# Gating folded into the second projection's weights, with tokens on the output's partitions

### Which function is being tuned?

```python
h = _layernorm(x, axis=-1) * (1 + ca) + sa          # per sequence rows sa, ca, ga, sb, cb, gb
# inside _L0_attn_ref: linear attention, then an MLP
x = x + attn
h = _layer_norm(x, ln2_w, ln2_b)
h = jax.nn.gelu(_linear(h, f1_w, f1_b), approximate=False)
x = x + _linear(h, f2_w, f2_b)
# back outside
x = x + ga * _L0_attn_ref(h, ...)
h = _layernorm(x, axis=-1) * (1 + cb) + sb
x = x + gb * _L0_ffn_ref(h, ...)                    # mixture of 16 experts, top 4
```

### What was edited?

The second product takes each 128-token tile of gf as the stationary operand, so tokens come out on partitions. Its moving operand f2g is the weight times the gate row of the sequence, which GpSimd makes every other step, and the gated bias gf2b is added to the input block xb by VectorE (a_xb). y2 and its transposes go. The cast h2_h moves from VectorE to ScalarE; gate_rows and the first a_X move to other places in VectorE's order. In the first pass the first norm of step 1 goes from ScalarE and GpSimd to VectorE, the normalisation u1 from VectorE to ScalarE between the gelus, and the split of the first weight between the attention tiles.

```diff
+        f2g = sb("f2g", [P, 2, 2, FC, P])
+        f2b_row = sb("f2b_row", [P, D])
+        gf2b = sb("gf2b", [P, 2, 2, D])
...
+                if c is None:
+                    load_x(xb, xb_in, s)
...
             def a_f2(s, i):
                 q, j = i // FC, i % FC
                 pe.wait_ge(gelu_done, 2 * FC * s + i + 1)
-                pe.matmul(psR[:, q, :], f2[:, j, :], gf[:, i % GF, :], start=(j == 0), stop=(j == FC - 1)).then_inc(f2_ps, 1)
-
-            def a_y2T(s, q):
-                pe.wait_ge(y2_ready, 2 * s + q + 1)
+                if j == 0:
+                    pe.wait_ge(f2g_ready, 2 * (s // 2) + q + 1)
                 for t in range(TILES):
-                    last = pe.transpose(psR[:, q, t * P:(t + 1) * P], y2[:, q, t * P:(t + 1) * P], ident[:, :])
-                last.then_inc(y2T_ps, 1)
+                    cols = slice(t * P, (t + 1) * P)
+                    last = pe.matmul(psR[:, q, cols], gf[:, i % GF, cols], f2g[:, s // 2 % 2, q, j, :],
+                                     start=(j == 0 and t == 0), stop=(j == FC - 1 and t == TILES - 1))
+                last.then_inc(f2_ps, 1)
...
-                            if c is None and i == 2 * FC - 1:
-                                a_y2T(s, 0)
...
                     if s is not None and n == 7:
-                        if c is not None:
-                            a_y2T(s, 0)
-                        else:
+                        if c is None:
                             p_transpose(p, 0)
-                        a_y2T(s, 1)
-                        if c is None:
                             p_transpose(p, 1)
                             p_qk(p, 0)
...
-            def m_norm(m, q):
-                act.wait_ge(shift_done["x"], m + 1)
-                normalise(u, xa, "x", q).then_inc(u_ready, 1)
...
+            def p_norm_tiles(p, first):
+
+                act.wait_ge(shift_done["h"], p + 1)
+                act.wait_ge(kT_ready, 2 * p)
+                act.wait_ge(qT_ready, 2 * p)
+                for k in (first, first + 1):
+                    last = act.activation(u1[:, k // TILES, k % TILES, :], h[:, k // TILES, k % TILES, :], ACT.Identity,
+                                          scale=rstd["h"][:, k:k + 1], bias=shift["h"][:, k:k + 1])
+                if first % TILES:
+                    last.then_inc(u1_ready, 1)
...
-            def a_y2(s, q):
-                act.wait_ge(f2_ps, 2 * FC * s + FC * q + FC)
-                if s == 0:
-                    act.wait_ge(s_weights, 3)
-                b = seq(s, q)
-                act.activation(y2[:, q, :], psR[:, q, :], ACT.Identity, scale=modc[:, GA, bass.ds(b, 1)],
-                               bias=gaf2b[:, bass.ds(b, 1)]).then_inc(y2_ready, 1)
...
+            def a_h2hi(s, q):
+                act.wait_ge(h2_ready, 2 * s + q + 1)
+                act.activation(h2_h[:, q, :], h2T[:, q, :], ACT.Copy).then_inc(h2hi, 1)
...
-                            if i == (6 if c is not None else 5):
-                                a_y2(s, 0)
+                            if c is None and i in (3, 4, 6, 7):
+                                p_norm_tiles(p, 2 * (3, 4, 6, 7).index(i))
                         if c is not None:
                             c_silu(c, n)
-                        a_y2(s, 1)
...
                     if s is not None and n == 12:
+                        if c is None:
+                            a_h2hi(s, 0)
                         a_tanh(s)
+                        if c is not None:
+                            a_h2hi(s, 0)
+                    if c is not None and n == (2 if c == LAST else 1):
+                        a_h2hi(c, 1)
...
-            def m_scale(m, q):
-                pool.wait_ge(u_ready, 2 * m + q)
-                pool.tensor_tensor(u[:, q, :, :], u[:, q, :, :], modrow(ROW_CA, m, q), ALU.mult).then_inc(u_scaled, 1)
-
-            def m_shift(m, q):
-                pool.wait_ge(u_scaled, 2 * (m - 1) + q + 1)
-                pool.tensor_tensor(h[:, q, :, :], u[:, q, :, :], modrow(ROW_SA, m, q), ALU.add).then_inc(h_ready, 1)
...
+            def a_f2g(s, q):
+
+                rows = modr[:, ROW_GA, seq(s, q), :]
+                pool.wait_ge(s_modr, NSEQ // 2 + 1 + s // 2)
+                if s:
+                    pool.wait_ge(f2_ps, 2 * FC * (s - 2))
+                pool.tensor_tensor(f2g[:, s // 2 % 2, q, :, :], f2[:, :, :], wide(rows, FC), ALU.mult).then_inc(f2g_ready, 1)
+                pool.tensor_tensor(gf2b[:, s // 2 % 2, q, :], f2b_row[:, :], rows, ALU.mult).then_inc(gf2b_ready, 1)
+
             def a_mix(s, q):
 
                 pool.wait_ge(x1_gated, 2 * s + q + 1)
-                pool.wait_ge(xb_in[q], 16 * s + 16)
+                pool.wait_ge(xb_ready, 2 * s + q + 1)
...
-                m_scale(1, q)
-                m_shift(1, q)
+                a_f2g(0, q)
...
-                            p_hb(s, p, 0)
-                            p_hb(s, p, 1)
-                            inv_std("h", 1)
-                        if s % 2 == 0:
-                            pool.wait_ge(s_modr, NSEQ // 2 + 1 + s // 2)
                         a_gate_x1(s, 0)
                         a_mix(s, 0)
                         a_gate_x1(s, 1)
                         a_mix(s, 1)
                         if c is None:
+                            inv_std("h", 1)
+                            p_hb(s, p, 0)
+                            p_hb(s, p, 1)
                             inv_std("x", m)
+                    if s and s % 2 == 0 and n in (2, 3):
+                        a_f2g(s, n - 2)
...
+            def a_xb(s, q):
+                dve.wait_ge(xb_in[q], 16 * s + 16)
+                dve.wait_ge(gf2b_ready, 2 * (s // 2) + q + 1)
+                dve.tensor_tensor(xb[:, q, :, :], xb[:, q, :, :], wide(gf2b[:, s // 2 % 2, q, :]), ALU.add).then_inc(xb_ready, 1)
+
             def a_X(s, q):
-                dve.wait_ge(y2T_ps, 2 * s + q + 1)
+                dve.wait_ge(f2_ps, 2 * FC * s + FC * q + FC)
                 dve.wait_ge(xg_ready, 2 * s + q + 1)
...
-            gates, gate_signs = modc[:, GA:GB + 1:GB - GA, :], rank[:, 0:2 * NSEQ].rearrange("p (j b) -> p j b", j=2)
-            sign_of(gates, gate_signs)
-            chain(clamp(gates, gate_signs))
-            dve.tensor_scalar(gaf2b[:, :], modc[:, GA, :], vecs[:, F2B:F2B + 1], None, ALU.mult)
+            sign_of(modc[:, GB, :], rank[:, 0:NSEQ])
+            chain(clamp(modc[:, GB, :], rank[:, 0:NSEQ]))
...
-            def split_f1():
-
-                chain(dve.tensor_scalar(raw_f1[:, 0, :], raw_f1[:, 0, :], vecs[:, LN2W:LN2W + 1], None, ALU.mult))
-                split(f1_h[:, :, :].rearrange("p a b -> p (a b)"), f1_l[:, :, :].rearrange("p a b -> p (a b)"),
-                      raw_f1[:, 0, :]).then_inc(s_weights, 1)
+            def split_f1(part):
+
+                hi, lo = f1_h[:, :, :].rearrange("p a b -> p (a b)"), f1_l[:, :, :].rearrange("p a b -> p (a b)")
+                if part == 0:
+                    chain(dve.tensor_scalar(raw_f1[:, 0, :], raw_f1[:, 0, :], vecs[:, LN2W:LN2W + 1], None, ALU.mult))
+                elif part == 1:
+                    chain(dve.tensor_copy(hi, raw_f1[:, 0, :]))
+                else:
+                    dve.tensor_tensor(lo, raw_f1[:, 0, :], hi.bitcast(F32), ALU.subtract).then_inc(s_weights, 1)
...
                 for n in range(2 * ALLU + 2):
                     if n == MLP_SLOT and s is not None:
+                        a_xb(s, 0)
+                        a_xb(s, 1)
                         if c is None:
+                            for q in range(2):
+                                m_h(p, q)
                             p_stats(p, 0)
                             p_stats(p, 1)
                         if m is not None:
@@ -1330,7 +1338,10 @@
                             if c is not None:
                                 aggregate("x", m)
                                 m_u(m)
-                                m_h(m, 0)
+                        if c is not None and c % 2 == 0 and s < LAST:
+                            gate_rows(c // 2 + 1)
+                        if c is not None and m is not None:
+                            m_h(m, 0)
                     links = list(range(*route_slots.get(n, (0, 0)))) if s is not None else []
                     if n == 2 * ALLU - 1:
                         while len(links) > 1:
@@ -1361,15 +1372,12 @@
                         a_x1stats(s, n)
                         if n == TILES - 1:
                             aggregate("x1", s)
+                        if n < TILES - 1 and c is None:
+                            split_f1(n)
                         if n == TILES - 1 and c is None:
-                            split_f1()
+                            m_u(p)
                     if c is None and n == MLP_SLOT:
-                        dve.wait_ge(rstd_done["h"], p + 1)
-                        for q in range(2):
```

(46 more changed lines are left out.)

### Where does the old version spend its time?

The page is one execution under the profiler, slowest core; times in us unless marked ns, Lnnn a source line. Parts: engine busy times, 40 slices in busy tenths (PEclk is TensorE's granted clock), DMA queues, the critical chain, the costliest instruction groups (busy, mean ns, idle before and its releaser), DMA issues.

```text
span 697.1 us, 9361 instructions
## 1 busy us (share of the span) xinstructions
PE 634.1 (91%) x2952; PEld 447.2 (64%) x2952; DVE 558.9 (80%) x1653; ACT 375.3 (54%) x638; POOL 352.1 (51%) x351
## 2 busy tenths in 40 slices
PE   6749799899999999899999999989999998998986
PEld 4536566566766667576766767666666765676765
DVE  7889869899889988889789988889765977178644
ACT  3545446554576356554476555654566543564543
POOL 2497135555465444645466354744455434354543
PEclk9779789999999999999999999999999998999999
DMA  7021100000300030000300020000200010000100
GB/s 240 25 61 35 57 1 0 1 15 6 103 0 1 15 108 0 0 2 16 107 0 1 16 91 17 0 2 16 77 0 1 16 52 26 0 1 15 46 5 27
DMA packets 29649, 20.92 MB, mean 30 GB/s; under 512 B 2144, under 2 KB 27680, under 8 KB 29600
## 3 DMA queue, kind: packets, MB, share of 16 engines
q1 hardware_dynamic: 29600, 20.33, 9.3%
HBM read 11.93 MB, written 4.19 MB: 23 GB/s over the span
## 4 chain that ended last, share of the span: by engine, by line
PE 42%; DVE 37%; issue 8%; POOL 7%; ACT 3%; DVEq 0%; POOLq 0%
PE psAB L334 5%; DVE un L992 5%; PE psAB L336 4%; PE psAB L335 4%; DVE h L1025 4%; DVE hid L1218 4%; DVE gu L1209 3%; PE psCY L334 3%; PE psR L434 3%; PE psCY L534 3%; PE psCY L336 2%; PE psCY L335 2%; PE psR L363 2%; PE psR L472 2%; DVE st_x L981 2%
## 5 line engine op out<-in xcount | busy, mean ns | idle before, releaser
L906 POOL TENSOR_TENSOR hid_l<-hid,hid_h 128x512 fp32r<-128x512 f32 x143 | 186.0, 1303 | 234.9 <-ACT hid_h L771 234.4
L764 ACT ACTIVATE g<-psAB 128x512 f32<-128x512 f32 x128 | 76.0, 594 | 109.4 <-PE psAB L336 108.4
L1209 DVE TENSOR_TENSOR gu<-psAB,g 128x512 f32<-128x512 f32 x128 | 87.7, 685 | 57.9 <-ACT g L764 43.1
L771 ACT ACTIVATE hid_h<-hid 128x512 fp32r<-128x512 f32 (+1 forms) x144 | 90.4, 628 | 69.9 <-DVE hid L1218 62.7
L334 PE MATMUL psAB<-h_h,w_h 128*128 128x512 f32 x256 | 114.5, 447 | 1.3 <-DVE gu L1209 1.2
L336 PE MATMUL psAB<-h_l,w_h 128*128 128x512 f32 x256 | 102.6, 401 | 0.0
L335 PE MATMUL psAB<-h_h,w_l 128*128 128x512 f32 x256 | 102.5, 400 | 0.0
L1218 DVE TENSOR_TENSOR hid<-psCY,gu 128x512 f32<-128x512 f32 x128 | 87.6, 685 | 8.2 <-PE psCY L534 6.2
L334 PE MATMUL psCY<-hid_h,w_h 128*128 128x512 f32 (+1 forms) x144 | 61.3, 426 | 10.6 <-POOL hid_l L906 10.0
L334 PEld LDWEIGHTS psAB<-h_h,w_h 128*128 128x128 f32 x256 | 49.1, 192 | 25.2 <-DVE gu L1209 7.5
L534 PE MATMUL psCY<-combT,sel 128*128 128x512 f32 x128 | 58.1, 454 | 7.0 <-DVE hid L1218 4.8
(11 more groups left out here) (238 smaller groups left out, 1255.6 us busy)
## 6 DMA issues: line engine op xcount, KB each, us to landing
xa<-in_x SPq DMA_DIRECT2D x16, 256.0 KB, 3.8
xb<-in_x SPq DMA_DIRECT2D x16, 256.0 KB, 4.3
Xo<-X SPq DMA_DIRECT2D x8, 512.0 KB, 3.2
out<-o SPq DMA_DIRECT2D x16, 256.0 KB, 2.3
X<-in_w1T SPq DMA_DIRECT2D x1, 512.0 KB, 4.8
Xo<-in_w3T SPq DMA_DIRECT2D x1, 512.0 KB, 5.6
gu<-in_w2T SPq DMA_DIRECT2D x1, 512.0 KB, 6.3
y<-in_sel SPq DMA_DIRECT2D x1, 512.0 KB, 5.4
```

Source lines behind the costliest of these rows:

```text
L764: act.activation(g[:, n % 2, :], psA[:, :], ACT.Silu).then_inc(silu_done, 1)
L771: act.activation(hid_h[rows, n % 3, :], hid[rows, n % 3, :], ACT.Copy).then_inc(hid_hi, 1)
L906: pool.tensor_tensor(hid_l[:, n % 3, :], hid[:, n % 3, :], hid_h[:, n % 3, :].bitcast(F32), ALU.subtract).then_inc(hid_lo, 1)
L1209: dve.tensor_tensor(gu[:, n % 2, :], psB[:, :], g[:, n % 2, :], ALU.mult).then_inc(gu_ready, 1)
```

### How long did it take before?

| | before |
|---|---|
| median of 3 runs | 698.1 us (697.93 to 699.08) |
| profiled execution | 698.87 us, its span 697.1 us |
| TensorE matmul busy | 634.1 us (91%) |
| VectorE busy | 558.9 us (80%) |
| ScalarE busy | 375.3 us (54%) |
| GpSimd busy | 352.1 us (51%) |
| mean granted TensorE clock | 0.961 of full |
| chain that ended last | PE 42%, DVE 37%, issue 8%, POOL 7%, ACT 3% |

### What happened to the run time?

New time over old: 1.0179, so slower.

The changed kernel takes 710.92 us (median of 4 runs, 709.05 to 711.28) against 698.06 us for the kernel before in the same session: a ratio of 1.0179, 95% interval 1.0162 to 1.0196. It is 12.9 us slower. The profiled execution took 709.05 us with a span of 707.0 us, 9.9 us longer than the span before. It is the fastest of the four runs; the others have spans of 708.4 to 709.2 us at a granted clock of 0.951 to 0.953 instead of 0.958. So the traces account for 9.9 us, and where the other runs lose up to 2.2 us more isn't shown.

What follows compares the result with a forecast made beforehand. The prediction took VectorE, not TensorE, to set the pace in slots 6 and 7 of the middle passes. Its terms, -3 + 7 - 5 - 5 + 1 + 3 = -2 us, gave 696 us, range 688 to 703.

Steps and rivals of the forecast that it cites:

- The forecast's own slow case: Bias additions count in full, ScalarE as tight as VectorE, casts give nothing, first pass loses 5 us: about 703 us.
- VectorE sets the pace in slots 6 and 7: Middle passes: h waits 2.85 us for GpSimd's hb, then takes 5.31 us; vector work before and behind that wait counts.
- The casts taken off VectorE: Seven passes: two VectorE instructions of 0.7 us saved a pass, about half counting, 5 us gained.
- The bias additions: Ahead of the first norm: two additions of 0.73 us each, 1.5 us a pass in five passes, 7 us lost.
- The first pass: u1 moves between the gelus and may hold them back until its statistics are there, 3 us lost.
- The gate rows: Three passes: 2.4 us of work moves into the 2.85 us wait, 1.8 us gained in each, 5 us.
- GpSimd's scaling of the weights: On GpSimd: the scaling of the weights costs perhaps 1 us.
- The product form as neutral: Second product: hardly changes, some 7.5 us at most before and 7.8 us as 64 small passes.
- The last two MLPs: No first norm beside them, so the transposes and two ScalarE evictions that go pay there: perhaps 3 us together.

### Why was the prediction wrong?

The forecast was 696 us with a range of 688 to 703, and an even chance of faster; the kernel took 710.9 us against 698.1, 12.9 us slower. **The main cause is vector work put ahead of the point where VectorE sets the pace: the two additions of the gated bias to the input block, and the first block addition with its statistics ahead of the expert products of slot 7.** Without the bias additions the changed kernel takes 701.2 us, 9.7 us less; with the order of the block addition put back, 703.4 us, 7.5 us less. The additions alone, put into the old kernel, made it 707.9 us, 9.9 us slower. With both undone and the first pass put back too, it takes 692.7 us, 5.3 us faster than the kernel before, though without the bias in its output.

The forecast's own slow case, 703 us, had the casts give nothing and the first pass lose 5 us; the bias additions were in the sum in full already. In the traces both came true, and the kernel was still about 8 us slower than that: the sum lacked a term.

- *That VectorE sets the pace in slots 6 and 7 was right.* Its h waits for GpSimd's hb, which waits for GpSimd's inverse deviation, which waits for VectorE's statistics. Work ahead of the statistics shifts the whole chain and leaves the 2.8 us wait as long as it was.
- *The order of the block addition was left out of the sum, and this is the step that failed.* The prediction counted the vector work of slots 6 and 7 as a sum, so that an exchange cost nothing. But the shared expert's first product writes the bank that hid of slot 7 reads. With hid 1.3 us later by this order alone (20.49 instead of 19.22 us after the first cast of pass 2, with the additions left out), that product, ScalarE's silu and then VectorE wait in turn: 8.5 us of VectorE idle time over the kernel, 0.4 us once the order is put back. At a granted clock of 1.00 the order costs 0.8 us in each of five middle passes, 4.0 us; the other 3.5 us between the medians came with a higher granted clock (0.961 to 0.966 instead of 0.951 to 0.958), which isn't shown to follow from the order.
- *The casts taken off VectorE, 5 us gained, gave nothing that shows: the largest term that was mis-sized.* With all three undone (additions, order, first pass), the two middle passes without gate rows have the casts on ScalarE, the new product form and no transposes, and they are 0.05 and 0.04 us shorter than before. Each cast had taken 0.45 us on average, not 0.7. No run moved the casts alone, so a gain that the rest of the change ate up isn't ruled out.
- *The bias additions, 7 us lost in five passes, were right for those passes; the first pass was left out.* In the old kernel they cost 1.2 us a pass and 6.0 us in the five middle passes together, but also 2.2 us in the first pass, where they stood beside GpSimd's hb and took 3.4 us instead of 1.3.
- *The first pass, 3 us lost by gelus that wait for statistics, was too small, and its mechanism only part of it.* The gelus waited 7.47 us and TensorE 5.62 us for them; up to the end of that pass 5.0 us were lost (0.9 + 4.1). With the norm tiles (the normalisation u1 on ScalarE) put behind the gelus and nothing else changed, the kernel took 707.5 us, 3.5 us less, but in its trace the first pass is only 0.7 us shorter, as VectorE then waits 1.65 us for ScalarE's tanh. Two things hold the first pass, and neither cure alone frees it: with the old arrangement but the additions in it stayed 3.2 us long, without the additions but with the tiles between the gelus 3.4 us; with both cured it is as long as before (65.35 against 65.34 us).
- *The gate rows, moved into the wait for hb, 1.8 us gained in each of three passes, were right.* With all three losses undone a pass that has them takes 79.21 us instead of 80.85, both at a granted clock of 1.00: 1.6 us. The same stretches hold GpSimd's scaling of the weights, for which the forecast took 1 us, so 1.6 us is what is left after it. The gate rows' move wasn't run by itself; it is named because the passes without gate rows gained nothing.
- *The product form as neutral was right as far as it shows.* Two blocks take 1.95 us as 16 small passes and 1.88 us as four large ones, and the passes without gate rows, with the casts moved and the transposes gone, stay as long as they were.
- *The last two MLPs, 3 us gained, gave 1.0 us* (0.51 and 0.50 us in the traces).

By the traces the balance is +5.0 us up to the end of the first pass, +6.0 us in the five middle passes and -1.0 us at the end, 9.9 us with rounding. At a granted clock of 1.00 the middle passes would be 6.0 us longer by the additions, 4.0 us by the order and 4.9 us shorter by what is left, 5.1 us; the remaining 0.9 us goes with the passes that ran at 0.98. The medians are 3 us further apart than the spans of the profiled runs; the changed kernel's other runs show a lower granted clock (0.951 to 0.953 instead of 0.958), and more than that isn't located.

### What carries over to other kernels?

When work moves to the engine that sets the pace, price it by where it stands. Ahead of a loop through another engine (statistics, inverse deviation, residual) it counted in full here: 1.28 us of additions made each middle pass 1.2 us longer. Inside the wait of that loop it is nearly free, as the gate rows were. Exchanging two instructions on the pacing engine isn't neutral when a third engine needs the later one to free a bank: look for who waits for each before counting only the sum. A change made of several moves can hide a gain; here each of the three passes with gate rows gained 1.6 us once the losses were undone. And compare passes at the same granted clock before pricing a move: here 0.02 of the clock went with up to 0.8 us of a pass, as much as the order of the block addition costs.

### What did the runs show of the hardware that wasn't expected?

Beside GpSimd, these VectorE instructions with two inputs in SBUF went at about GpSimd's pace. In pass s = 2 of the changed kernel the four instructions of h took 5.29 us beside GpSimd's four instructions on xg of 1.27 to 1.31 us, about one for one, and 1.13 us later in the pass with GpSimd idle for most of it:

```profile
218.63 1.13 DVE L1030 SCALAR_TENSOR_TENSOR h<-u,rstd_x,modr 128x128 f32<-128x128 f32 x4
```

The two bias additions took 1.28 us in pass 2 and 3.37 us beside hb. The Trainium skill, page "SBUF — State Buffer", section "Who interferes with whom", says that a VectorE instruction with two SBUF inputs contends with a GpSimd instruction that reads SBUF; the trace agrees, at 0.28 against 1.32 us for one instruction of h.

The clock of the set-up differed between kernels. With three parts undone, the attention tiles between 30 and 42 us ran at a granted clock of 0.50, the 1.2 GHz level, where the kernel before had 1.00, the 2.4 GHz level; TensorE was busy for 11.88 us of that stretch instead of 7.27 us, by the stretches of both traces:

```profile
30.00:42.00 12.00, 7.27 (x60) 4.98 (x60) 11.23 (x58) 7.68 (x15) 10.43 (x10) 1.00 0.17 51
```

and, with the three undone:

```profile
30.00:42.00 12.00, 11.88 (x60) 8.13 (x60) 8.17 (x41) 7.45 (x15) 10.13 (x10) 0.50 0.15 45
```

The columns are the stretch, its length, busy time of PE, PEld, DVE, ACT and POOL with instructions, the granted clock, DMA share and GB/s. The 60 matrix products are the same. Its first cast comes 1.32 us late, though its later passes are none the worse. The changed set-up isn't shown to be the reason: the old kernel with the bias additions alone, whose set-up is that of the kernel before, had 0.57 in the same stretch.

In the middle passes too the clock fell at places that differ from trace to trace: between 294 and 300 us in the kernel before (pass 3), between 140 and 146 us in the changed kernel (pass 1), nowhere in passes 1 to 5 with the order of the block addition put back. Before either fall TensorE stood still for part of slot 7: it was busy for 4.85 of the 8 us from 134 to 142 in the changed kernel. But from 298 to 304 us (pass 3) it was busy for 2.96 of 6 us, and the clock stayed at 1.00.
